# First attention of a two-layer graph and expert network: the scores of four heads in four row groups, in halves of the queries

## The edit

The scores of a block are made for 512 queries and all four heads at a time, where before they were made for 1024 queries and one head at a time. Query and key parts stay as they lie in DRAM (head h in partitions 32h to 32h+31, high and low part side by side) and are loaded with four contiguous DMAs per batch, where eight rearranging ones stacked them. A head's scores are three matmuls of 32 rows (high x high, high x low, low x high; low x low is dropped), and the heads' matmuls follow each other in four row groups, each head into its own bank of 0, 1, 6, 7. The score semaphore moves once per half, and an exponential covers 512 queries of two heads. `pm` is laid out as half, head, query.

```diff
--- before.py
+++ after.py
@@ -224,7 +224,7 @@
             for u in range(2):
                 sp.wait_ge(stored[u], 16 * (B + 2))
             for u in range(2):
-                for r in range(H + 1):
+                for r in range(buffers.LOADS):
                     buffers.load(sp, u, u, r)
             sp.wait_ge(edge_made, C)
             sp.dma_start(scr.edge, edge).then_inc(edge_stored, 16)
@@ -438,12 +438,12 @@
 class Attention0Buffers:
 
     SLOTS = 4
-    LOADS = 4 + 4 + 1
+    LOADS = 4 + 1
 
     def __init__(self, k, scr):
         self.scr = scr
         a = Arena(k)
-        self.pm = a.take([self.SLOTS, H, N])
+        self.pm = a.take([self.SLOTS, 2, H, N // 2])
         self.den = a.take([N])
         self.r_in = a.take([HS])
         self.r_out = a.take([HS])
@@ -460,20 +460,19 @@
         self.begin = a.at
         self.q, self.keys, self.v = [], [], []
         for u in range(2):
-            self.q.append(a.take([H, N], F16))
-            self.keys.append(a.take([H, N], F16))
+            self.q.append(a.take([2, N], F16))
+            self.keys.append(a.take([2, N], F16))
             self.v.append(a.take([N]))
         self.loaded = [k.sem(f"a_loaded{u}") for u in range(2)]
 
     def load(self, sp, b, u, r):
 
         at = bass.ds(b, 1)
-        if r == H:
+        if r == 4:
             sp.dma_start(self.v[u], self.scr.v[at].rearrange("o p t -> (o p) t")).then_inc(self.loaded[u], 16)
-            return
-        for dst, j in ((self.q[u], r // 2), (self.keys[u], 2 + r % 2)):
-            sp.dma_start(dst[r * HS:(r + 1) * HS, :, :],
-                         self.scr.parts[at, j].rearrange("o (h d) t -> d (o h) t", h=H)).then_inc(self.loaded[u], 16)
+        else:
+            dst = (self.q, self.keys)[r // 2][u]
+            sp.dma_start(dst[:, r % 2, :], self.scr.parts[at, r].rearrange("o p t -> (o p) t")).then_inc(self.loaded[u], 16)
 
 
 def attention0(k, scr, buffers, experts_next):
@@ -494,6 +493,11 @@
     VAR = C + COMBINE
     Y_STEPS = VAR + C
     DEN_BANK, CTX_BANK = 4, 2
+    BANKS = (0, 1, 6, 7)
+
+    def weights(c, n):
+
+        return pm[:, c % SLOTS, n // 2, 2 * (n % 2):2 * (n % 2) + 2, :].rearrange("p h t -> p (h t)")
     back, tail = Peeled.back, Peeled.tail
 
     with nc.Block() as block:
@@ -538,7 +542,7 @@
 
             def body(b, u, _):
                 for c in range(C):
-                    if 2 <= c <= H + 2 and not isinstance(b, int):
+                    if 2 <= c < 2 + LOADS and not isinstance(b, int):
                         if c == 2:
                             sp.wait_ge(pv_done, C * b + SLOTS)
                         buffers.load(sp, b + 1, 1 - u, c - 2)
@@ -563,16 +567,20 @@
             pe.sem_inc(o_done, 2)
             pe.sem_inc(pv_done, SLOTS)
 
-            def scores(b, u, half_b, c, h):
-                pe.wait_ge(exp_done, 4 * (C * b + c) + h + 1)
-                for half in range(2):
-                    nc.tensor.matmul(k.ps[:, 6 * (h % 2) + half, :], k.ident16[:], halves(k.masks[:, c, :])[half],
+            def scores(b, u, half_b, c, half):
+                at = 4 * (C * b + c) + 2 * half
+                for h in range(H):
+                    if h % 2 == 0:
+                        pe.wait_ge(exp_done, at + h // 2 + 1)
+                    nc.tensor.matmul(k.ps[:, BANKS[h], :], k.ident16[:], halves(k.masks[:, c, :])[half],
                                      start=True, stop=False)
-                if c == 0 and h == 0:
+                if c == 0 and half == 0:
                     pe.wait_ge(loaded[u], 16 * LOADS * (half_b + 1))
-                for half in range(2):
-                    last = nc.tensor.matmul(k.ps[:, 6 * (h % 2) + half, :], buffers.keys[u][:, h, c * P:(c + 1) * P],
-                                            halves(buffers.q[u][:, h, :])[half], start=False, stop=True)
+                for n, (qp, kp) in enumerate(((0, 0), (0, 1), (1, 0))):
+                    for h in range(H):
+                        rows = slice(h * HS, (h + 1) * HS)
+                        last = nc.tensor.matmul(k.ps[:, BANKS[h], :], buffers.keys[u][rows, kp, c * P:(c + 1) * P],
+                                                halves(buffers.q[u][rows, qp, :])[half], start=False, stop=(n == 2))
                 last.then_inc(score_done, 1)
 
             def denominators(b, u, c):
@@ -584,7 +592,7 @@
                 for half in range(2):
                     for h in range(H):
                         last = nc.tensor.matmul(k.ps[h * HS:(h + 1) * HS, DEN_BANK + half, :], k.ones[:],
-                                                halves(pm[:, c % SLOTS, h, :])[half], start=True, stop=True)
+                                                pm[:, c % SLOTS, half, h, :], start=True, stop=True)
                 last.then_inc(den_done, 1)
 
             def values(b, u, c):
@@ -608,11 +616,9 @@
             def body(b, u, half_b):
                 for c in range(C):
                     scores(b, u, half_b, c, 0)
-                    scores(b, u, half_b, c, 1)
                     if g := back(b, u, c, DEN_LAG):
                         denominators(*g)
-                    scores(b, u, half_b, c, 2)
-                    scores(b, u, half_b, c, 3)
+                    scores(b, u, half_b, c, 1)
                     if c == PROJECT_AT and not is_first(b):
                         project(b - 1, 1 - u, C * b + PROJECT_AT + 1)
                     if g := back(b, u, c, PV_LAG):
@@ -640,14 +646,15 @@
 
             def body(b, u, _):
                 for c in range(C):
-                    for h in range(H):
+                    for n in range(4):
                         g = C * b + c
-                        if h == 0:
+                        if n == 0:
                             act.wait_ge(pv_done, g + 1)
-                        act.wait_ge(score_done, 4 * g + h + 1)
-                        nc.scalar.activation(pm[:, c % SLOTS, h, :], k.bank2(6 * (h % 2)), ACT.Exp,
+                        if n % 2 == 0:
+                            act.wait_ge(score_done, 2 * g + n // 2 + 1)
+                        nc.scalar.activation(weights(c, n), k.bank2(BANKS[2 * (n % 2)]), ACT.Exp,
                                              scale=SCALE).then_inc(exp_done, 1)
-                        if h == 1 and (older := back(b, u, c, DEN_LAG)):
+                        if n == 1 and (older := back(b, u, c, DEN_LAG)):
                             copy_den(*older)
 
             def last():
@@ -661,9 +668,9 @@
             dve.sem_inc(y_added, 1)
             dve.sem_inc(res_done, C)
 
-            def clip(b, u, c, h):
-                dve.wait_ge(exp_done, 4 * (C * b + c) + h + 3)
-                p = pm[:, c % SLOTS, h, :]
+            def clip(b, u, c, n):
+                dve.wait_ge(exp_done, 4 * (C * b + c) + n + 3)
+                p = weights(c, n)
                 nc.vector.tensor_scalar(p, p, E_LO, E_HI, ALU.max, ALU.min).then_inc(clip_done, 1)
 
             def reciprocal(b, u, c):

```

## What the kernel has to compute

```python
def _L0_gnn_ref(x, adj_matrix, Wq, bq, Wk, bk, Wv, bv, Wo, bo, gamma, beta):
    # B=8, N=1024, H=4 heads, Dh=32, Nc=8 blocks of CHUNK=128 keys
    kc = k.reshape(B, H, Nc, CHUNK, Dh)
    vc = v.reshape(B, H, Nc, CHUNK, Dh)
    scores = jnp.einsum('bhnd,bhjcd->bhnjc', q, kc) / jnp.sqrt(Dh)
    scores = jnp.clip(scores, -10.0, 10.0)
    mask = adj_matrix.reshape(N, Nc, CHUNK)[None, None]
    scores = jnp.where(mask == 0, -10.0, scores)
    attn = jax.nn.softmax(scores, axis=-1)      # within each block of 128 keys
    ctx = jnp.einsum('bhnjc,bhjcd->bhnd', attn, vc)
    out = ctx.transpose(0, 2, 1, 3).reshape(B, N, Dout) @ Wo.T + bo
    ...                                         # residual and layernorm
```

## Baseline

| | |
|---|---|
| time, median of 3 | 1971.56 us (1970.60 to 1971.67) |
| time of the profiled execution | 1970.68 us |
| its span in the profile | 1968.9 us |
| mean granted TensorE clock | 0.936 of full speed |
| TensorE busy | 1680.7 us (85% of the span) |
| VectorE busy | 1493.7 us (76%) |
| ScalarE busy | 770.2 us (39%) |
| GpSimd busy | 537.6 us (27%) |
| exponentials of the first attention (L648) | 256 of 1026 ns |
| score matmuls (L574) | 512 of 128x128, 512 columns |

### Profiler output for the unedited kernel

The page is one execution under the profiler, slowest core; times in us unless marked ns, Lnnn a source line. Parts: engine busy times, 40 slices in busy tenths (PEclk is TensorE's granted clock), DMA queues, the critical chain, the costliest instruction groups (busy, mean ns, idle before and its releaser), DMA issues. The chain is left out here.

```text
span 1968.9 us, 34259 instructions
## 1 busy us (share of the span) xinstructions
PE 1680.7 (85%) x12566; PEld 794.5 (40%) x12628; DVE 1493.7 (76%) x2677; ACT 770.2 (39%) x1065; POOL 537.6 (27%) x616
## 2 busy tenths in 40 slices
PE   5659999999997599999995767777773699999998
PEld 3423333333332266666664622222221244444443
DVE  6536776877777788888885679999994577777775
ACT  2546665666663344445542600010001333333331
POOL 3420000000000045555545100000022155555554
PEclk9979999999998799999997579999997699999999
DMA  8663554445433000000001612232202000000000
GB/s 267 250 159 91 130 137 119 115 120 140 126 103 123 23 1 1 1 2 2 2 2 49 266 52 78 78 121 100 78 21 72 0 12 11 11 11 11 11 5 17
DMA packets 88444, 143.55 MB, mean 73 GB/s; under 512 B 31648, under 2 KB 54880, under 8 KB 86784
## 3 DMA queue, kind: packets, MB, share of 16 engines
q1 hardware_dynamic: 87744, 141.34, 23.7%
q10 hardware_dynamic: 576, 0.53, 0.1%
HBM read 107.22 MB, written 34.60 MB: 72 GB/s over the span
## 5 line engine op out<-in xcount | busy, mean ns | idle before, releaser
L1461 PE MATMUL ps<-arena 128*128 128x512 f16 x1536 | 345.8, 381 | 0.0
L1235 DVE SCALAR_TENSOR_TENSOR arena<-arena,masks 128x1024 f32<-128x1024 f32 x256 | 318.5, 1316 | 5.9 <-PEq L1187 5.3
L648 ACT ACTIVATE arena<-ps 128x1024 f32<-128x1024 f32 x256 | 249.1, 1026 | 145.7 <-PE ps L574 145.5
L1204 PE MATMUL ps<-arena 128*32 128x512 f32 x2048 | 242.8, 618 | 73.7 <-DVE arena L1235 73.7
L667 DVE TENSOR_SCALAR arena<-arena 128x1024 f32<-128x1024 f32 x256 | 169.7, 677 | 99.7 <-ACT arena L648 98.9
L1461 PEld LDWEIGHTS ps<-arena 128*128 128x128 f16 x1536 | 150.7, 98 | 179.8 <-issue 3.2
L1881 ACT ACTIVATE arena<-ps 128x512 f16<-128x512 f32 x256 | 152.2, 596 | 172.2 <-PE ps L1811 170.4
L1847 PEld LDWEIGHTS ps<-arena 128*128 128x128 f16 x3072 | 191.1, 98 | 60.0 <-DVE arena L1986 5.0
L1986 DVE SCALAR_TENSOR_TENSOR arena<-ps,arena 128x512 f16<-128x512 f32 x256 | 172.7, 686 | 55.4 <-ACT arena L1881 54.6
L1811 PE MATMUL ps<-arena 128*128 128x512 f16 x768 | 208.4, 382 | 6.4 <-DVE arena L1986 6.3
L1847 PE MATMUL ps<-arena 128*128 128x128 f16 x3072 | 210.9, 219 | 1.4 <-DVE arena L1986 0.7
(11 more groups left out here) (196 smaller groups left out, 2012.8 us busy)
## 6 DMA issues: line engine op xcount, KB each, us to landing
arena<-rec_rows SPq DMA_DIRECT2D x256, 128.0 KB, 2.7
arena<-qk_parts SPq DMA_DIRECT2D x64, 256.0 KB, 4.0
arena<-gat_rows SPq DMA_DIRECT2D x8, 2048.0 KB, 7.2
qk_parts<-arena SPq DMA_DIRECT2D x8, 1024.0 KB, 4.4
gat_values<-arena SPq DMA_DIRECT2D x16, 512.0 KB, 2.7
arena<-gat_values SPq DMA_DIRECT2D x16, 512.0 KB, 8.4
x_res<-x SPq DMA_DIRECT2D x8, 512.0 KB, 7.4
arena<-adj SPq DMA_DIRECT2D x8, 512.0 KB, 8.5
```

Source lines behind the costliest of these rows:

```text
L648: nc.scalar.activation(pm[:, c % SLOTS, h, :], k.bank2(6 * (h % 2)), ACT.Exp, scale=SCALE).then_inc(exp_done, 1)
L1204: last = nc.tensor.matmul(k.ps[h * HS:(h + 1) * HS, 4 * u + bank + half, :], w[:, u, c * P + h * HS:c * P + (h + 1) * HS], halves(pm[:, 4 ...
L1235: nc.vector.scalar_tensor_tensor(out=pm[:, 4 * (c % 2) + h, :], in0=rows[:, u, h, :], scalar=small[:, u, c * H + h:c * H + h + 1], in1=edg ...
L1461: last = nc.tensor.matmul(k.bank2(bank)[:, at_col:at_col + n], h[:, u, hp, j, i * P:(i + 1) * P], w2[:, wp, j, piece * n:(piece + 1) * n], ...
```

## A guess before measuring

The prediction took TensorE (busy 468 of 480 us) and the almost equally long row-sum path to bind the first attention. TensorE's net 13 us, less likely waits and helped by lighter loads, became 10 us off: 1961 us, range 1946 to 1980.

## On the chip

New time over old: 0.992, so faster.

| | before | after |
|---|---|---|
| time, median | 1971.62 us | 1957.98 us (1952.90 to 1960.10) |
| ratio | | 0.992, 95% interval 0.990 to 0.994 |
| time of the profiled execution | 1970.68 us | 1955.88 us |
| its span | 1968.9 us | 1954.0 us |
| first mask matmul of the first attention | 128.7 us | 117.1 us |

The kernel became 13.6 us faster, and the forecast was 1961 us in 1946 to 1980. But the last two rows of the table put 11.6 us ahead of the attention and 0.3 us into it. (The other 3.0 us between the two spans lie behind the last divide, where almost all of the work is in stages that the change doesn't touch. The last divide starts at 634.1 us before and at 622.2 after, so the attention runs beyond the 616 us given at the start.)

A forecast was written before the change was run, and what follows sets the result against it.

The forecast's parts named there:

- gain of 10 us: Whole kernel: the amount the prediction took off the time, after 13 us on TensorE, likely small waits and lighter loads.
- Net about minus 0.2 us per block, 13 us in all: First attention, TensorE: score matmuls save 0.43 us per block, extra array-shape switches give back 0.2 us.
- the loop from divide to divide by way of DRAM at 7.19 us: First attention, row-sum path: reciprocals travel through DRAM between two divides, 7.19 us, unchanged by the edit.
- cap of 20 us on the gain: First attention: the loop's floor of 7.19 us per block would limit the gain to 20 us.
- a block of 7.50 us: First attention, TensorE: busy 468 of 480 us, so each of 64 key blocks was taken as 7.50 us.
- The halved loads: First attention: query and key loads halve in bytes, relieving the DMA beside the round trip; no size given.
- The row groups overlap: First attention, score matmuls: 24 of 32 rows cost six slots, 1.29 us per block, instead of 1.72 us.
- the prediction's rival of 2190 us: First attention: row groups don't overlap, 3.4 us more per block, about 2190 us; no own chance, slower overall 0.20.
- One more switch of array shape per half: First attention, TensorE: about 0.1 us per half block, giving back 0.2 us per block.
- small waits: First attention: two exps of 1.95 us beside 1.86 us of sums or values, without bank alternation; waits called likely.

## Afterwards

### Why the prediction was right in its number and wrong in its reason

**The main cause.** The kernel is 0.8% (13.6 us) faster because the first attention starts 11.6 us earlier (117.1 instead of 128.7 us), and it does so because of its loads of queries and keys. The first stage ends when a 2 MB store has landed; the attention's first loads, for two batches, are issued ahead of it on the same DMA queue. The loads of queries and keys among them went from sixteen of 256 KB into 32 partitions each to eight into 128 partitions each, and the store landed after 6.3 us instead of 17.9. With the loads changed alone the kernel took 0.9929 of before (0.9907 to 0.9951), the whole gain; with the row groups alone, 1.0041 (1.0014 to 1.0069). Moving the second batch's first loads of the old kernel behind the store, and nothing else, gave 0.9949 (0.9930 to 0.9968).

**Where the 11.6 us come from.** With eight more contiguous loads, which brought the bytes back to those of before, the start moved back by 3.7 us. So the form alone, at equal bytes, is worth 7.9 us. That doesn't make the bytes the smaller part: with the form of before and about half of the bytes ahead of the store (the second batch's loads moved behind it), the store landed after 6.9 us and the start came 9.4 us earlier. Either one nearly clears the way for the store, so the 11.6 us can't be split into two shares. The rate was about 200 GB/s while loads into 32 partitions ran and 380 to 410 GB/s with loads into 128. The Trainium skill, "SBUF — State Buffer", section "Door 1: The DMA port swizzle", says that partitions 0 to 31 reach only 8 of the 16 ports a DMA can write to, and gives 189 GB/s for 1 MiB in that range; this trace agrees, about 200 GB/s, and it was not enough that successive loads went to different quarters.

**The term that failed.** The forecast of 1961 us was within 3 us of the measured 1958, and that was luck: it took its gain of 10 us from "Net about minus 0.2 us per block, 13 us in all" on TensorE, which gave nothing that shows at the end, and had no term for the attention's start, which gave 11.6 us. The saving is real on TensorE: a block that waits for nothing goes from 7.37 to 7.16 us. But from the first mask matmul to the last divide the profiles differ by 0.3 us (505.4 and 505.1), and row groups alone made the kernel slower. Against the kernel with the loads changed alone, the changed one's attention is even 4.8 us longer (505.1 and 500.3), 4.1 of them ahead of the first divide. Two waits took the saving back. TensorE's idle time ahead of the value matmuls rose from 7.0 to 16.2 us, for divides that wait for the reciprocals; and in the first three blocks it waits 4.4 us for exponentials, 0.7 before.

The prediction had named the reason of the first, the loop from divide to divide by way of DRAM at 7.19 us, but used it only as a cap of 20 us on the gain. That cap came from a block of 7.50 us, which is 480 us divided by 64; the stretch held 501 of the 512 score matmuls, and projections and waits beside them. From the 7.37 us of a block that waits for nothing, the cap is 64 times 0.18, 11.5 us, less than the 13 it was to hold. It also took one good round trip for the floor of every block; the mean distance of two divides was 7.7 us before and 7.6 after. With the reciprocal put ahead of the divide, which shortens that loop, TensorE's wait for the divides fell from 15.4 to 7.6 us, so the loop does make these waits.

**The halved loads.** The prediction mentioned them, as relief for the round trip inside the blocks. There is a sign of that (with the loads changed alone the attention lasted 500.3 us instead of 505.4, one profile each), but their large effect was where they stand, ahead of a store that everyone waits for. The page before had a row that tells it, TensorE idle for 13.3 us ahead of the first mask matmul (L569), and a view of the DMAs there gives 17.9 us for the store of `edge_rows`; in the kernels where nothing held it up it landed after 6.2 to 6.9 us.

**The clock.** TensorE's clock is a rival of small size: in the first 3 us of the attention it was granted at 0.53 before, near the lower of its two levels, and at 1.00 in the changed kernel, which by estimate is worth 1.5 us at most (3 us at half speed).

**What held.** The row groups overlap: twelve matmuls of 512 columns start and give way to the next kind in 0.76 us, where one after the other would take twelve times 0.215, 2.6 us; the prediction's rival of 2190 us, in which they don't overlap, did not come. One more switch of array shape per half costs about 0.1 us: four masks take 0.97 us where four slots of 0.215 are 0.86, and the twelve take 0.76 us where three slots are 0.65. The prediction expected small waits because a head's scores no longer alternate between two pairs of banks. Once sums and values stand between the halves there are none: the masks follow the sixteen-matmul block at its own pace of 1.85 us. In the first three blocks nothing covers the exponentials yet, and there it costs: the first value matmul came 19.2 us after the first mask matmul, and 15.8 us with the loads changed alone and the order of before. The Trainium skill, "TensorE: Matmul & The Clock Gate", section "Part 3: Packing small matmuls — row/col tiling", gives 3.07 times for four row groups of 512 columns; here, switch included, 2.6 over 0.76 is 3.4 times, more than the page has.

**What stays open.** How much time the round trip costs in the changed kernel: the attention with the loop shortened is 9.6 us shorter in the profile, the ratios (0.991 with an interval of 0.6%, and 0.992) don't resolve it. Nor is it settled how much slack TensorE has: a fourth product, 27 us of TensorE work, cost 25 us by the ratios and 16.5 us of attention in the profile. Why row groups alone were slower by 8 us and not merely equal is shown in part: the attention was 7.3 us longer, and 5.2 of them lie ahead of the first divide, in the blocks where TensorE waits for exponentials; the rest is shown only as more waiting for the divides (14.6 us more ahead of the value matmuls). And the wait of the divides for the reciprocals was 42.4 us in the kernel before and 31.1 in the changed one, so why it reaches TensorE now is argued, not measured: with the cheaper matmuls TensorE runs closer to the round trip's pace and has less to absorb a late one.

### What to carry to other kernels

When a change touches loads, look for every place they are issued, and above all for a store or a barrier queued behind them; its landing time against its size tells what stands in the way. Moving the loads of the second batch behind the store gave 10 us in the old kernel, without touching a matmul. A saving on an engine that is 97% busy can be worth less than its sum when a loop of nearly the same length runs beside it: count a part of it only, and look at the loop first. Look at the first blocks by themselves: what covers a wait in the steady state may not be there yet. Where a barrier hangs on loads, compare their form: those into 128 partitions moved twice as fast here as those into 32.

### What the runs showed of the hardware

- Loads of 256 KB into 32 partitions each, back to back, moved about 200 GB/s; nearly the same number of packets and bytes into 128 partitions each moved mostly 380 to 410 GB/s. Over the whole kernel a load landed after a median of 4.0 us in the one form and 2.8 us in the other.
- A 2 MB store landed after 6.2 to 6.9 us with little or nothing in its way, after 10.0 us behind 5.2 MB of loads into 128 partitions, and after 17.9 and 18.9 us behind 5.2 MB of which 4.2 MB went into 32 partitions each.
- Matmuls of 32 rows in four row groups, with f16 operands, 128 output columns of the array and one PSUM bank per group, overlap, though each matmul has its own weight load of 93 ns: 12 of 512 columns in 0.76 us, where one after the other would take 2.6.
- In the changed kernel they add to what a full-array matmul of bf16 has left in the same bank. A switch between the two shapes costs about 0.1 us, by estimate: 0.97 us for four masks where four slots of 0.215 are 0.86, 0.76 for the twelve where three slots are 0.65.
